# A fixed stage for 16 flagged matrices between the main pass and the loop over flagged chunks

### What is the reference?

```python
m = W.shape[-1]
I = jnp.eye(m, dtype=W.dtype)
W_eps = W + EPS * I
alpha = 2.0 / (_fro(W_eps) + 1e-08)
X = alpha * jnp.swapaxes(W_eps, -2, -1)
for _ in range(NUM_ITERS):
    X = X @ (2.0 * I - W_eps @ X)
residual = jnp.sqrt(jnp.sum((I - W_eps @ X) ** 2, axis=(-2, -1)))
invalid = ~jnp.isfinite(X).all(axis=(-2, -1)) | ~jnp.isfinite(residual) | (residual > 1.0)
X = jax.lax.cond(invalid.any(), lambda x: jnp.where(invalid[..., None, None], jnp.linalg.pinv(W_eps), x), lambda x: x, X)
# ...
x = x + _L0_conv_ref(_gn(x))
```

### What does the change do?

Between the flags and the loop over chunks stands a new, straight stage for the first 16 flagged matrices, in two sides of eight. The keys come to one partition by eight products with the identity. For each side the row of the normed matrix, the stored answer and `x` are loaded by number: ScalarE issues 16 loads for each side, SyncE eight. One buffer of 128x64 for each matrix holds two 64x64 matrices, one in the upper and one in the lower 64 partitions (the matrix and its plain inverse, or their Gram products). Fifteen squarings with four rescalings by the trace give the largest and the smallest singular direction. The smallest is taken out of the inverse, with two corrections, and sums of squares are compared with fixed bounds: `good` says whether this stage's result stands, `gone` whether the direction is to be dropped, in which case `cand` replaces the stored answer. All 16 answers are stored, then the flagged matrices that are not `good` go to the loop over chunks, whose arithmetic is as before; `count` is the number of flagged matrices less those that are good. The tables of the loop are now made by GpSimd, some constants and the row of ranks in the last turn of the main pass, and the loop loads each chunk's matrices in its own pass.

The diff, cut to its core:

```diff
--- before.py
+++ after.py
@@ -19,6 +19,8 @@
 MU = 2.5e-4
 CAP = 1e3
 SLOTS, HALF = 8, 4
+NEAR, SIDE = 16, 8
+POWERS = (4, 4, 4, 3)
 ROUNDS, SQUARES = 5, 3
...
+        near_a, near_b, near_c = ([t[:, 512 * g:512 * g + 512].rearrange("p (s w) -> p s w", w=M) for g in range(2)]
+                                  for t in (pair[0], pair[1], hold))
+        near_t = [sums, small]
...
+        LAST = len(POWERS)
+        ENDS = [1 + sum(POWERS[:i + 1]) for i in range(LAST)]
+        AWAY = ENDS[-1] + 1
+        above, below = slice(0, M), slice(M, P)
...
+        def near_numbers(eng, g):
+            return [eng.value_load(near_i[0:1, SIDE * g + s:SIDE * g + s + 1], min_val=0, max_val=MAPS - 1)
+                    for s in range(SIDE)]
...
+            near = []
+            for g in range(2):
+                sp.wait_ge(s_npicked, g + 1)
+                near.append(near_numbers(sp, g))
+                for s in range(SIDE):
+                    sp.dma_start(old[below, SIDE * g + s, :], out_maps[bass.ds(near[g][s], 1)]
+                                 .rearrange("o h w -> (o h) w")).then_inc(s_nold[g], 16)
+            for g in range(2):
+                sp.wait_ge(s_nans[g], 1)
+                for s in range(SIDE):
+                    sp.dma_start(out_maps[bass.ds(near[g][s], 1)].rearrange("o h w -> (o h) w"),
+                                 old[below, SIDE * g + s, :]).then_inc(s_nstore, 16)
+            sp.wait_ge(s_nstore, 16 * NEAR)
             sp.wait_ge(s_count, 1)
             sp.wait_ge(s_table2, TABLES2)
             sp.sem_inc(s_gstore, 16 * SLOTS)
@@ -417,23 +501,15 @@
                 return [sp.value_load(pick_i[0:1, bass.ds(c * SLOTS + s, 1)], min_val=0, max_val=MAPS - 1)
                         for s in range(SLOTS)]
 
-            def load_corners(which):
+            with chunks(sp) as c:
+                sp.wait_ge(s_picked, c + 1)
+                which = numbers(c)
                 for s in range(SLOTS):
                     sp.dma_start(corner[0:M, s, M:P], normed[bass.ds(which[s], 1)]
                                  .rearrange("o h w -> (o h) w")).then_inc(s_gload, 16)
-
-            sp.wait_ge(s_picked, 1)
-            load_corners(numbers(0))
-            with chunks(sp) as c:
-                which = numbers(c)
                 for s in range(SLOTS):
                     sp.dma_start(xg[M:P, s, :], x_maps[bass.ds(which[s], 1)]
                                  .rearrange("o h w -> (o h) w")).then_inc(s_gxx, 16)
-
-                sp.wait_ge(s_picked, c + 2)
-                apart(sp)
-                load_corners(numbers(c + 1))
-                sp.wait_ge(s_gload, (c + 2) * LOADS)
                 sp.wait_ge(s_gdve, (c + 1) * 2 * DVE_ST)
                 for s in range(SLOTS):
 
...
+            def share(k):
+
+                return 2 if k % EVEN == EVEN - 1 else 1
+
+            for steps, of_eye, of_square in ((SIGN, sign_a, sign_b), (INV, inv_a, inv_b)):
+                for k, (a, bb) in enumerate(steps):
+                    nc.gpsimd.tensor_scalar(of_eye[:, k, :], eye[:, :], a / share(k), None, ALU.mult)
+                    last = nc.gpsimd.memset(of_square[:, k:k + 1], -bb / share(k))
+                last.then_inc(s_table2, 1)
+            pool.wait_ge(s_done, 1)
+            for r in range(2):
+                pool.wait_ge(s_out[r], 128 * EIGHTHS)
+            nc.gpsimd.memset(part[:, :], 0.0).then_inc(s_table2, 1)
+            for big in (corner, zm, pm):
+                nc.gpsimd.memset(big[:, :, :], 0.0).then_inc(s_table2, 1)
...
-            nc.tensor.matmul(small[0:EIGHTHS, 64:64 + P], flags[:, :], eye[:, :], start=True, stop=True)\
-              .then_inc(s_taken, 1)
+            for e in range(EIGHTHS):
+                last = nc.tensor.matmul(pair[0][0:1, P * e:P * e + P], flags[:, e:e + 1], eye[:, :],
+                                        start=True, stop=True)
+            last.then_inc(s_taken, 1)
+
+            def near_has(g, stage):
+                pe.wait_ge(s_nev[g], stage + 1)
+
+            def of_side(g, *products):
+
+                for s in range(SIDE):
+                    q = SIDE * g + s
+                    for to, half, left, right, rows_of in products:
+                        rhs = right[rows_of, :] if right is eyes else right[rows_of, q, :]
+                        last = nc.tensor.matmul(to[g][half, s, :], left[rows_of, q, :], rhs, start=True, stop=True)
+                return last
+
+            def traces(g, n):
+                pe.wait_ge(s_ntrace[g], n + 1)
+                return nc.tensor.matmul(near_t[g][:, 0:SIDE], half_ones[:, :], trace[:, SIDE * g:SIDE * g + SIDE],
+                                        start=True, stop=True)
+
+            pe.wait_ge(s_ones, ONES)
+            pe.wait_ge(s_counted, 1)
+            for g in range(2):
+                near_has(g, 0)
+                of_side(g, (near_a, below, straight, eyes, above), (near_a, above, straight, eyes, below))\
+                    .then_inc(s_npe[g], 1)
+            for g in range(2):
+                near_has(g, 1)
+                of_side(g, (near_a, above, across, across, below), (near_a, below, across, across, above))
+                traces(g, 0).then_inc(s_npe[g], 1)
+            for k in range(2, AWAY):
+                for g in range(2):
+                    near_has(g, k)
+                    last = of_side(g, (near_a, above, power, power, above), (near_a, below, power, power, below))
+                    if k in ENDS:
+                        last = traces(g, 1 + ENDS.index(k))
+                    last.then_inc(s_npe[g], 1)
+            for g in range(2):
+                near_has(g, AWAY)
+                of_side(g, (near_a, above, straight, power, below), (near_a, below, power, straight, below),
+                        (near_b, above, across, power, below), (near_c, above, across, straight, below))\
+                    .then_inc(s_npe[g], 1)
+            for g in range(2):
+                near_has(g, AWAY + 1)
+                of_side(g, (near_a, above, across, z1, below), (near_a, below, straight, z1, above)).then_inc(s_npe[g], 1)
+            for g in range(2):
+                near_has(g, AWAY + 2)
+                of_side(g, (near_a, below, z1, twice, above), (near_a, above, z1, twice, below)).then_inc(s_npe[g], 1)
+            for g in range(2):
+                near_has(g, AWAY + 3)
+                pe.wait_ge(s_nimage, g + 1)
+                of_side(g, (near_a, above, across, z2, below), (near_a, below, image, z2, above)).then_inc(s_npe[g], 1)
+            for g in range(2):
+                near_has(g, AWAY + 4)
+                of_side(g, (near_a, above, off, off, above), (near_a, below, off, off, below))
+                traces(g, 1 + LAST).then_inc(s_npe[g], 1)
+            for g in range(2):
+                near_has(g, AWAY + 5)
+                of_side(g, (near_a, below, z2, planes, above), (near_a, above, across, planes, below)).then_inc(s_npe[g], 1)
+            for g in range(2):
+                near_has(g, AWAY + 6)
+                of_side(g, (near_b, above, across, z3, below), (near_b, below, planes, z3, below)).then_inc(s_npe[g], 1)
+            for g in range(2):
+                pe.wait_ge(s_nnorm[g], 5)
+                for half, ones in enumerate((top_ones, low_ones)):
+                    last = nc.tensor.matmul(near_t[g][:, 5 * SIDE * half:5 * SIDE * half + 5 * SIDE], ones[:, :],
+                                            norms[:, g, :, :], start=True, stop=True)
+                last.then_inc(s_npe[g], 1)
 
             pe.wait_ge(s_count, 1)
+            pe.wait_ge(s_table2, TABLES2)
...
+
+            for g in range(2):
+                act.wait_ge(s_npicked, g + 1)
+                which = near_numbers(act, g)
+                for s in range(SIDE):
+                    act.dma_start(straight[above, SIDE * g + s, :], normed[bass.ds(which[s], 1)]
+                                  .rearrange("o h w -> (o h) w")).then_inc(s_nrows[g], 16)
+                for s in range(SIDE):
+                    act.dma_start(xs[below, SIDE * g + s, :], x_maps[bass.ds(which[s], 1)]
+                                  .rearrange("o h w -> (o h) w")).then_inc(s_nx[g], 16)
+            for k in range(2, AWAY):
+                if k not in ENDS:
+                    act.wait_ge(s_npe[1], k + 1)
+                    nc.scalar.activation(power[:, SIDE:NEAR, :], near_a[1], ACT.Copy).then_inc(s_nev[1], 1)
+            for g in range(2):
+                act.wait_ge(s_npe[g], AWAY + 1)
+                nc.scalar.activation(image[above, SIDE * g:SIDE * g + SIDE, :], near_b[g][above], ACT.Copy)\
+                  .then_inc(s_nimage, 1)
+            for g in range(2):
+                side = slice(SIDE * g, SIDE * g + SIDE)
+                act.wait_ge(s_nev[g], AWAY + 7)
+                nc.scalar.activation(lengths[above, side, :], near_a[g][above], ACT.Square)
```

(190 more changed lines are left out.)

117 lines of the change are left out of this document (75 added, 42 removed).

### What does the profiler show before the change?

How to read it: one execution, slowest core, us unless ns; L and a number is a source line. 1 busy time by engine, 2 the same in 40 slices (tenths; PEclk the granted TensorE clock), 3 DMA queues, 4 the chain that set the end, 5 groups by cost and what they waited for, 6 DMA issues and landing times.

```text
span 2679.5 us, 114895 instructions
## 1 busy us (share of the span) xinstructions
PE 1615.1 (60%) x52114; PEld 1464.9 (55%) x52114; DVE 1835.4 (68%) x4225; ACT 403.1 (15%) x569; POOL 871.3 (33%) x1580
## 2 busy tenths in 40 slices
PE   2074374485557457555745855646063699868992
PEld 2064364475446346554734755545053698758982
DVE  2867977687787868778786877881714766666663
ACT  0021121112112211311221131221030000000000
POOL 0423554444444444444444444451510000000000
PEclk9587686778778767877777787777585799978996
DMA  4212212313241231314123121301211000000000
GB/s 117 58 35 81 49 36 65 62 40 65 56 75 35 66 60 42 67 50 81 36 65 62 39 51 29 57 3 27 40 22 34 0 0 0 0 6 0 0 0 4
DMA packets 280126, 108.41 MB, mean 40 GB/s; under 512 B 275584, under 2 KB 275584, under 8 KB 275584
## 3 DMA queue, kind: packets, MB, share of 16 engines
q1 hardware_dynamic: 279680, 101.62, 18.0%
HBM read 67.76 MB, written 33.82 MB: 38 GB/s over the span
## 4 chain that ended last, share of the span: by engine, by line
PE 49%; DVE 25%; issue 16%; POOL 6%; ACT 2%; DMA 1%; SPq 1%; DVEq 0%; POOLq 0%; ACTq 0%
PE pair L550 28%; PE pair L776 12%; DVE hold L1151 4%; DVE tt L1149 4%; POOL ll L490 2%; POOL tp L488 2%; DVE dn L1145 2%; PE pair L783 2%; PE pair L784 2%; PE pair L602 2%; DVE stats L1071 1%; DVE hold L1132 1%; PE sums L665 1%; DVE rec L1143 1%; DVE tt L1176 1%
## 5 line engine op out<-in xcount | busy, mean ns | idle before, releaser
L488 POOL TENSOR_TENSOR tp<-dn,ll 128x31 f32<-128x31 f32 (+15 forms) x744 | 363.2, 488 | 830.9 <-DVE dn L1145 803.0
L490 POOL TENSOR_TENSOR ll<-ll,tp 128x31 f32<-128x31 f32 (+15 forms) x744 | 400.4, 538 | 58.3
L1151 DVE TENSOR_TENSOR hold<-hold,tt 128x961 f32<-128x961 f32 (+30 forms) x744 | 384.1, 516 | 25.7
L1149 DVE TENSOR_TENSOR tt<-hold,dn 128x961 f32<-128x961 f32 (+30 forms) x744 | 378.2, 508 | 25.6
L550 PE MATMUL pair<-vv,factor_t 32*32 32x96 f32 (+1 forms) x4096 | 154.1, 312 | 127.7 <-DVE factor_t L1174 95.4
L550 PE MATMUL pair<-vv,gg 32*32 32x64 f32 x8192 | 172.0, 249 | 67.6 <-issue 67.4
L550 PE MATMUL pair<-rows 32*32 32x64 f32 x8192 | 156.9, 239 | 89.8 <-issue 78.4
L550 PEld LDWEIGHTS pair<-vv,factor_t 32*32 32x32 f32 x4096 | 137.4, 146 | 133.7 <-DVE factor_t L1174 95.8
L550 PEld LDWEIGHTS pair<-vv,gg 32*32 32x32 f32 x8192 | 157.2, 128 | 96.9 <-issue 96.9
L550 PE MATMUL pair<-vv 32*32 32x64 f32 (+1 forms) x8192 | 170.6, 234 | 54.3 <-issue 46.3
L550 PEld LDWEIGHTS pair<-rows 32*32 32x32 f32 x8192 | 145.4, 122 | 98.4 <-issue 86.7
(11 more groups left out here) (191 smaller groups left out, 2559.5 us busy)
## 6 DMA issues: line engine op xcount, KB each, us to landing
rows<-normed SPq DMA_DIRECT2D x256, 128.0 KB, 3.3
gx<-x_dram SPq DMA_DIRECT2D x16, 1024.0 KB, 5.2
normed<-gx SPq DMA_DIRECT2D x16, 1024.0 KB, 4.5
xq<-x_dram SPq DMA_DIRECT2D x128, 128.0 KB, 3.7
out_dram<-xq SPq DMA_DIRECT2D x128, 128.0 KB, 3.0
corner<-normed SPq DMA_DIRECT2D x24, 16.0 KB, 1.9
xg<-x_dram SPq DMA_DIRECT2D x16, 16.0 KB, 1.9
out_dram<-answer SPq DMA_DIRECT2D x16, 16.0 KB, 1.7
```

What stands on the lines that cost most here:

```text
L488: link(nc.gpsimd.tensor_tensor(area, dn[:, k, k + 1:H].unsqueeze(2).broadcast_to([P, n, m]), ll[:, k, 0:m].unsqueeze(1).broadcast_to([P, n ...
L490: link(nc.gpsimd.tensor_tensor(ll[:, k + 1:H, 0:m], ll[:, k + 1:H, 0:m], area, ALU.subtract))
L1149: link(nc.vector.tensor_tensor(area, row.unsqueeze(2).broadcast_to([P, n, n]), down.unsqueeze(1).broadcast_to([P, n, n]), ALU.mult))
L1151: link(nc.vector.tensor_tensor(rest, rest, area, ALU.subtract))
```

### How fast was the old version?

| | |
|---|---|
| median of 3 runs | 2679.61 us (2677.4 to 2686.99) |
| the profiled execution | 2681.2 us, its span 2679.5 us |
| mean granted TensorE clock | 0.774 |
| busy over the span | PE 1615.1 us (60%), DVE 1835.4 us (68%), ACT 403.1 us (15%), POOL 871.3 us (33%) |
| chain that ended last | PE 49%, DVE 25%, issue 16%, POOL 6%, ACT 2% |
| costliest line behind the main pass | L776, `pair<-cm` 128x128, x1248, 182.7 us busy |
| transfers of the chunk loop | `corner<-normed` x24, `xg<-x_dram` x16, `out_dram<-answer` x16, 16.0 KB each |

### What was predicted before the run?

After the last flag the kernel was taken as one chain of product and eviction with nothing else overlapping; loads done at 2064, plus 55 for powers, 45 for certifying and 20 for stores and empty loop, gave about 2185 us, range 2140 to 2270.

### Faster or slower?

New time over old: 0.9275, so faster.

The changed kernel took 2490.19 us, median of 4 runs (2482.89 to 2492.15), against 2678.51 us (2677.34 to 2686.99) for the kernel before: a ratio of 0.9275, 95% interval 0.9254 to 0.9295. It is 7% faster, and 305 us slower than the 2185 us forecast as the likeliest case, outside the range of 2140 to 2270 us.

The account below looks back on a forecast made before the run.

Parts of the forecast that it names:

- Likeliest is all: New stage after the flags: all 9 to 16 flagged matrices are certified, so both loop passes go, 595 us.
- a whole pass of 298 us comes back: Loop over chunks: if even one matrix is not certified, about 2490 us, still faster; chance 1 in 5.
- both passes back: Loop behind the new stage: too many fail their bounds, more than eight are left, about 2790 us; slower given 0.04.
- Two passes of 298 and 297 us go: Loop over chunks: with every flagged matrix certified, both passes vanish, 595 us, and the new stage is added.
- About 10 us from the last flag to the first number of a matrix to load: Start of the new stage: without the trip through transfers or waiting for memsets, about 10 us against the old path's 20 us.
- about 27 us until the second side of eight is loaded: Stage's loads: 16 per side issued one after another by one engine, two sides, about 27 us, to 2064.
- About 55 us for the powers, the fifteen squarings: New stage's powers: about eight plain squarings at 2.5 us and four rescalings at 8 us, about 55 us.
- the four rescalings, each with the squaring ahead: Within the powers: 8 us for each of four, in which VectorE does some eight passes of 0.69 us.
- A plain squaring of both sides: Within the powers: 2.5 us for each of about eight plain squarings.
- the forecast of 2 to 2.5 us: Stage's 64x64 products: half the columns but twice the number of the old, 2 to 2.5 us for both sides, estimated.
- About 45 us for taking the direction out and certifying: Stage's last part: eight stages with 40 to 45 more VectorE passes and small linked operations, about 45 us.
- About 20 us for stores and the empty loop: Kernel's end: stores no longer one by one, plus the empty loop, some 20 us instead of 39.

### Why was the prediction wrong?

**The main cause of the measured time.** The change took one of the loop's two passes out and not both, because four flagged matrices fail the new stage's residual test. One pass costs the same for one matrix as for eight. With every flagged matrix counted as certified (the failing ones then keep their plain inverse) the kernel took 2155.41 us; with one pass for each matrix left it took 3402.68 us and made four passes; and the one pass that the changed kernel makes costs 318.4 us, measured on one chip between it (2486.36 us) and a kernel that leaves none because it makes two copies of the inverse equal first (2167.96 us), and the same 318.4 us from the end of the stage's stores to the end of the span in the two traces. Behind the flags the profile of before has 20 us of keys and tables, passes of 298 and 297 us and a tail of 39 us, 654 us; the one of after has the stage with 128 us, a gap of 22 us, a pass of 282 us and a tail of 29 us, 461 us. The difference of 193 us, less 2 us by which the flags come later, is the gain: the two spans differ by 190.1 us.

**The step that failed: "Likeliest is all" that the new stage certifies.** The forecast took it that all flagged matrices pass, and gave a single failure only 1 chance in 5. The range of 2140 to 2270 us left that branch out altogether. The branch itself was named, "a whole pass of 298 us comes back: about 2490 us", and 2490.19 us was measured; that the two agree so closely is luck. The forecast's own terms add up to 2185 + 298 = 2483 us (and to 2780 us, not 2790 us, with both passes back); from the flags on they held 158 us for the stage and its end, where 142.2 us were measured, and 298 us for the pass, where 318.4 us were measured, and the two errors nearly cancel. The weighing of the branches had no row under it. The number of matrices left was decided by the arithmetic of the certificate, and the profile of the kernel before can't show that. What the diff did show was not read: the correction multiplies one stored copy with a factor made from the other. The copies differ by rounding; by the algebra that difference passes through at first order, and each further correction doubles it. The runs are in line with it: one more correction raised the number left from four to nine. Making the second copy the exact transpose of the first, a stage of about 3 us, brought it to none, with every bound in its place. Opening the residual's bound from 1e-6 to 1e-4 alone also left none (2153.07 us), so the four lie in that interval. The sizes of the single residuals were not read out, and which four matrices they are stays open.

**Two passes of 298 and 297 us go.** One went, and it went whole: a batch that is empty costs no pass, as forecast. The pass that remains became dearer, and the forecast had put that at nothing: its price of 298 us was 20 us short of the 318.4 us measured. With several passes one behind the other their stores lie 309.9 us apart, and 296.0 us in the kernel before (2354.08 to 2650.08). There the loads of the next eight matrices stood ahead of the stores; now they begin 7.5 us behind the last store (2454.45 to 2461.99), and the first product comes another 6.5 us later. Besides the loads there is the end of the loop: with no pass the span ends 9.0 us behind the last store, with one pass 17.6 us; what fills these 8.6 us was not looked into.

**About 10 us from the last flag to the first number of a matrix to load, about 27 us until the second side of eight is loaded.** Measured 7.0 us (2028.15 to 2035.16) and 32.0 us. Together 39 us, as against 37 forecast. The limit is that one engine issues all 16 loads of a side, one after another in 10.4 us, and that 4.4 us in which it reads eight numbers lie between the two sides. (The 14 us that the forecast took from the kernel before as the way to the first product run to the first eviction, at 2060.55 us; the first product starts at 2058.33 us.)

**About 55 us for the powers, the fifteen squarings.** Measured 43 us. The larger part of the difference are the four rescalings, each with the squaring ahead: put at 8 us, they took 5.8 us (9.66 us for four squarings less two plain ones of 1.95 us), 9 us less in all, since the products of one side run while VectorE rescales the other (PE is busy for 8.8 of these 9.66 us). A plain squaring of both sides was put at 2.5 us and took 1.95 us, 4 us less for eight of them. For the products alone the forecast of 2 to 2.5 us held, at its lower end: 2.0 us of PE for both sides. But its reason, half the columns and twice the number of the old stage (2.05 us), miscounted. The old stage is 16 records for eight products, the new one 64 records for 32, four times the number; one behind the other, at half the columns, they would take about 4.1 us (an estimate from the 2.05 us). Two lines of the timeline of PE in the changed kernel show what makes up for it:

```profile
2111.50 0.27 PE L869 MATMUL pair<-power,straight 64*64 64x64 f32 x1 [0.57 <-DVE power L1498]
2111.51 0.27 PE L869 MATMUL pair<-straight,power 64*64 64x64 f32 x1
```

The product of the upper and that of the lower 64 partitions start 0.01 us apart and run side by side. So the right 2 us came from two things left out that cancel. The Trainium skill says in "TensorEngine Tiling (Array Packing)", Key Properties, that different tiles can load weights and multiply in parallel; this trace agrees, with 0.01 us between the starts of two products of 0.27 us.

**About 45 us for taking the direction out and certifying.** Measured 42.5 us (2112.40 to 2154.9). Counting VectorE's passes at 0.69 us each was enough, since VectorE is busy for 35.4 of these 42.5 us.

**About 20 us for stores and the empty loop.** With every flagged matrix counted as certified, 10.86 us of stores and 8.6 us behind them. The stage's 16 stores take less time than the loop's 8, each of which waits for the one before (10.13 and 12.59 us in the changed kernel).

### What carries over to other kernels?

Where a change adds a cheap path with a test and leaves the expensive path behind it in whole batches, the time is a staircase in the number that fails, and one failure costs a full step (here 318 us). Forecast the number that fails before the cost of the path, and look at how the certificate's own arithmetic rounds. Where an iteration holds a matrix and its transpose and multiplies one by a factor of the other, keep the two exactly equal ahead of it: one product with the identity, about 3 us here, took away a pass of 318 us, while repeating the correction made things worse. To read a hidden count from a kernel, let it set the number of turns of a loop; the trace then shows the count.

### What did the runs show of the hardware that was not expected?

The main pass, which the experiments do not touch, ended at 2008.7 to 2015.0 us in six profiles on one chip, at 2021.4, 2022.0 and 2026.6 us in three on another, and at 2028.2 us in the first profile of the changed kernel. Profiles taken at different times therefore differ by up to 19.5 us for the same work, seven times the 2.7 us that the additional stage costs. Even on one chip, one after another, four executions of the same kernel lay 16 us apart (2157.64 to 2174.05 us). So the price of the pass was taken between kernels that ran on the same chip, and from a point behind the main pass.
